# Moving a quantised feed-forward layer into the following attention's loop, and splitting the shared expert jobs of a mixture-of-experts layer

## The edit

The block of the quantised layer is gone. Its work for a batch becomes three phases (quantise, up, down) of the second attention's loop, ahead of the four phases that were there, so the loop starts three steps earlier. All of it goes through one PSUM bank (`ps_f`), in four pieces of 256 of the 1024 hidden columns; silu(g) is computed as g/2 times (1 + tanh(g/2)), one ScalarE function and two VectorE operations per piece. Rounding back to whole numbers moves from VectorE to GpSimd. To free that bank, two attention banks become one (`ps_mix`), and two SBUF tiles are overwritten in place. The weights of the second attention are loaded during the first; zeros for the DRAM buffers, the router's weights, the shared weights and the routed down weights (`w_down`) are loaded or written inside the loop. Among the experts' jobs, ten batches' shared jobs come first, then the 128 routed ones, then the last six batches' shared jobs; the sums are added between the last of these. The middle loop's prologue and the router's steps for the last batch are set to fewer jobs accordingly.

```diff
...
+            att = keep.attention
...
+            for dst, src in ((att.norms[:, :], w.norms), (att.w_k[:, :, :], w.k.rearrange("(k p) n -> p k n", p=P)),
+                             (att.w_v[:, :, :], w.v1.rearrange("(k p) n -> p k n", p=P)),
+                             (att.w_q[:, :, :], w.q.rearrange("(k p) n -> p k n", p=P))):
+                sp.dma_start(dst, src).then_inc(keep.attention_in, 16)
...
+            sp.wait_ge(keep.attention_in, 4 * 16)
...
-def layer0_ffn(nc, keep, w):
...
-                    act.activation(silu[:, :], ps_gate[:, :], ACT.Silu, scale=gate_scale[:, slot, 0:1]).then_inc(silu_ready, 1)
...
-def layer1_attention(nc, keep, w, shared_in):
+def middle_layers(nc, keep, w, shared_in, weights_in):
...
+        ps_f = bank("ps_f")
+        ps_f_bf = ps_f[:, :].bitcast(BF16)
...
+            return tuple(b if 0 <= b < NB else None for b in (i + 4, i + 3, i + 2, i + 1, i, i - 1, i - 2))
...
+            for i in range(-4, NB):
...
+                if b == 1:
+                    sp.dma_start(att.w_o[:, :, :], w.o.rearrange("(h p) n -> p h n", p=P)).then_inc(w_in, 16)
+                    for dst, src in ((r.w_r[:, :, :], w.router.rearrange("(k p) n -> p k n", p=P)), (r.earlier[:, :], w.earlier),
+                                     (r.numbers[:, :], w.numbers)):
+                        sp.dma_start(dst, src).then_inc(r.w_in, 16)
+                    sp.wait_ge(zeros_made, 2)
+                    for k in range(3):
+                        fill(k)
+                elif b == 2:
+                    for k in range(3, FILLS):
+                        fill(k)
+                elif b == 3:
+                    sp.dma_start(keep.shared_gu[:, :, :, :], w.gu[EXPERTS:].rearrange("e (k p) n -> p e k n", p=P)).then_inc(shared_in, 16)
+                elif b >= 4 and b % 2 == 0 and b // 2 - 2 < EXPERTS // GROUP_E:
+                    group = slice((b // 2 - 2) * GROUP_E, (b // 2 - 1) * GROUP_E)
+                    for k in range(2):
+                        sp.dma_start(keep.w_down[:, group, k, :],
+                                     w.down_e[group, k * FH:(k + 1) * FH, :].rearrange("e p n -> p e n")).then_inc(weights_in[b // 2 - 2], 16)
...
+            def gate_up(b, k):
+                pe.wait_ge(f_x_read, b + 1)
+                if k:
+                    pe.wait_ge(hidden_ready, 2 * (PIECES * b + k))
+                else:
+                    after(pe, f_done, b)
+                for o in range(2):
+                    for c in range(KD):
+                        mm = pe.matmul(ps_f[:, o * PIECE:(o + 1) * PIECE], x_int_t[:, c, :], w_gu[o][:, c, k * PIECE:(k + 1) * PIECE],
+                                       start=(c == 0), stop=(c == KD - 1))
+                mm.then_inc(gu_ready, 1)
...
+                    if g == 0 and up is not None:
+                        turn_quantised(up)
+                    if g == 1 and down is not None:
+                        turn_hidden(down)
+                    if g >= 2 and up is not None:
+                        gate_up(up, 2 * g - 4)
...
+                    if g == 1 and down is not None:
+                        come_down(down)
+                    if g >= 2 and up is not None:
+                        gate_up(up, 2 * g - 3)
...
+            def multiply(b, k):
+                dve.wait_ge(curve_ready, PIECES * b + k + 1)
+                dve.scalar_tensor_tensor(product[:, k % 2, :], curve[:, k % 2, :], 1.0, ps_f[:, 0:PIECE],
+                                         ALU.add, ALU.mult).then_inc(hidden_ready, 1)
+            def hide(b, k):
+                if k == 0:
+                    after(dve, h_int_ready, 2 * b)
+                dve.wait_ge(hidden_ready, 2 * (PIECES * b + k) + 1)
+                dve.scalar_tensor_tensor(hidden[:, k * PIECE:(k + 1) * PIECE], product[:, k % 2, :], gate_scale[:, b % 2, 0:1],
+                                         ps_f[:, PIECE:2 * PIECE], ALU.mult, ALU.mult).then_inc(hidden_ready, 1)
...
+                    if up is not None and g >= 2:
+                        multiply(up, 2 * g - 4)
+                    if up is not None and g == 2:
+                        hide(up, 0)
+                if up is not None:
+                    hide(up, 2)
                 if first is not None:
                     norm(first, GROUPS)
-                    if first + 1 < NB:
-                        normalise(first + 1)
+                if up is not None:
+                    multiply(up, 3)
+                if down is not None:
+                    normalise(down)
+                if up is not None:
+                    hide(up, 3)
+                if up is not None:
+                    hidden_scale(up, 0)
...
+            def curve_of(b, k):
+                act.wait_ge(gu_ready, PIECES * b + k + 1)
+                act.wait_ge(gates_ready, b + 1)
+                after(act, hidden_ready, 2 * (PIECES * b + k) - 3)
+                act.activation(curve[:, k % 2, :], ps_f[:, 0:PIECE], ACT.Tanh, scale=gate_scale[:, b % 2, 0:1]).then_inc(curve_ready, 1)
...
+        EARLY_BATCHES = 10
+        ROUTED = SHARED * EARLY_BATCHES
+        LATE = ROUTED + ROUTED_JOBS
...
+        def shared(s):
+            return s < ROUTED or s >= LATE
...
+            sp.wait_ge(gu_ready, LATE)
...
+            for b0, b1 in ((0, 4), (4, 8), (8, 12), (12, 14), (14, 16)):
+                sp.wait_ge(x_done, 2 * ((b0 // CHUNK) + 1))
+                if b1 > EARLY_BATCHES:
+                    sp.wait_ge(y_read, ROUTED_JOBS + b1)
+                sp.dma_start(out[b0:b1].rearrange("b p n -> p b n"), keep.x[:, b0:b1, :]).then_inc(out_done, 16)
+            sp.wait_ge(out_done, 5 * 16)
...
+            def add_sums(k):
+                chunk, a = k // 2, k % 2
+                part = slice(chunk * CHUNK, (chunk + 1) * CHUNK)
+                dve.wait_ge(rows_in[chunk], 16 * (ROUTED_JOBS // 4 + 2))
+                after(dve, x_done, k)
+                if chunk >= 2:
+                    dve.wait_ge(y_read, ROUTED_JOBS + (12, 12, 15, 16)[k - 4])
+                dve.tensor_tensor(keep.x[:, part, :], keep.x[:, part, :], sums[:, a, part, :], ALU.add).then_inc(x_done, 1)
...
+                if s >= JOBS + 3 - 2 * NB // CHUNK:
+                    add_sums(s - (JOBS + 3 - 2 * NB // CHUNK))
...
```

More of the change, by code:

```diff
@@ L909 @@
+PIECES = 4
+PIECE = F0 // PIECES
 HEADS1, GROUPS, HD1 = 16, 4, 128
@@ L1060, in layer1_attention @@
         w_q, w_k, w_v, w_o, norms, w_in = att.w_q, att.w_k, att.w_v, att.w_o, att.norms, keep.attention_in
+        w_scale, three, down_gate = keep.ffn.scale, keep.ffn.three, keep.ffn.down_gate
+        w_gu = [keep.ffn.ternary[:, k, :].rearrange("p (k f) -> p k f", k=KD) for k in range(2)]
+        w_d = keep.ffn.ternary[:, 2, :].rearrange("p (k n) -> p k n", k=KF)
+        f_xn = sb("f_xn", [P, D])
+        x_top = sb("x_top", [P, 1])
+        x_scale = sb("x_scale", [P, 2, 1])
+        x_inv = sb("x_inv", [P, 2, 1])
+        gate_scale = sb("gate_scale", [P, 2, 3])
+        x_int = sb("x_int", [P, D], BF16)
+        x_int_t = sb("x_int_t", [P, KD, P], BF16)
+        curve = sb("curve", [P, 2, PIECE])
+        product = sb("product", [P, 2, PIECE])
+        hidden = sb("hidden", [P, F0])
+        h_top = sb("h_top", [P, 1])
+        h_scale = sb("h_scale", [P, 2, 1])
+        h_inv = sb("h_inv", [P, 1])
+        h_mult = sb("h_mult", [P, 2, 1])
+        out_scale = sb("out_scale", [P, 2, 1])
+        h_int = sb("h_int", [P, F0], BF16)
+        h_int_t = sb("h_int_t", [P, KF, P], BF16)
+        f_stats = sb("f_stats", [P, 6])
+        empty = keep.empty
         k_weight = sb("k_weight", [P, 1])
@@ L1075, in layer1_attention @@
         sums_inv = sb("sums_inv", [P, 2, SHARE])
-        weights = sb("weights", [P, 2, SHARE, P])
         weights_t = sb("weights_t", [P, 2, WIDTH])
@@ new lines, in turn_hidden, with come_down @@
+            def turn_hidden(b):
+                pe.wait_ge(h_int_ready, 2 * (b + 1))
+                if b + 1 < NB:
+                    pe.wait_ge(f_x_read, b + 2)
+                for c in range(KF):
+                    mm = pe.transpose(ps_f_bf[:, c * P:(c + 1) * P], h_int[:, c * P:(c + 1) * P], keep.identity_bf[:, :])
+                mm.then_inc(h_turned, 1)
+            def come_down(b):
+                pe.wait_ge(h_read, b + 1)
+                for c in range(KF):
+                    mm = pe.matmul(ps_f[:, 0:D], h_int_t[:, c, :], w_d[:, c, :], start=(c == 0), stop=(c == KF - 1))
+                mm.then_inc(down_ready, 1)
@@ L1186, in turn_weights @@
                 pe.wait_ge(weights_ready, n + 1)
-                after(pe, w_t_ready, n)
+                after(pe, out_read, n)
                 for h in range(SHARE):
-                    mm = pe.transpose(ps_w[:, h * P:(h + 1) * P], weights[:, g % 2, h, :], keep.identity[:, :])
+                    mm = pe.transpose(ps_mix[:, h * P:(h + 1) * P], probs[:, g % 2, h, :], keep.identity[:, :])
                 mm.then_inc(w_turned, 1)
@@ L1200, in merge @@
```

(169 more changed lines are left out.)

424 lines of the change are left out of this document (116 added, 308 removed).

## What the kernel has to compute

```python
x = x + tanh(g_xattn[0]) * L0_xattn(layernorm(x), ctx, ctx)        # 16 heads of 8
x = x + tanh(g_ffn[0])   * L0_ffn(layernorm(x))                    # 256 -> 1024 -> 256
x = x + tanh(g_xattn[1]) * L1_xattn(layernorm(x), ctx)             # 16 heads of 128, 4 key groups
x = x + tanh(g_ffn[1])   * L1_ffn(layernorm(x))                    # 32 experts, top 6, and a shared one

def _qlinear(x, w):                       # used three times by L0_ffn
    wq, ws = _quant_weight(w)             # clip(round(w / mean|w|), -1, 1)
    xq, xs = _quant_act(x)                # round(x / s), s = max|x| of the token / 127 + eps
    return einsum('bsi,oi->bso', xq, wq) * xs * ws
gate = silu(_qlinear(x, w_gate)); up = _qlinear(x, w_up)
return _qlinear(gate * up, w_down)        # the end of L0_ffn

# L1_ffn: each token goes to its top 6 of 32 experts (up to a capacity), and through a shared one
g = einsum('ecd,edf->ecf', xe, w_gate); u = einsum('ecd,edf->ecf', xe, w_up)
ye = einsum('ecf,efd->ecd', silu(g) * u, w_down)
return y + silu(x2d @ ws_gate) * (x2d @ ws_up) @ ws_down
```

## Where the time went without the edit

| what | us |
|---|---|
| median of three runs (1470.09 to 1473.40) | 1472.91 |
| profiled execution, its own time | 1469.11 |
| span of its profile | 1467.2 |
| TensorE matmul busy | 1262.5 (86%) |
| VectorE busy | 824.0 (56%) |
| ScalarE busy | 637.6 (43%) |
| GpSimd busy | 548.6 (37%) |

### Profiler output for the unedited kernel

The page is one execution under the profiler, slowest core; times in us unless marked ns, Lnnn a source line. Parts: engine busy times, 40 slices in busy tenths (PEclk is TensorE's granted clock), DMA queues, the critical chain, the costliest instruction groups (busy, mean ns, idle before and its releaser), DMA issues. The chain is left out here.

```text
span 1467.2 us, 25345 instructions
## 1 busy us (share of the span) xinstructions
PE 1262.5 (86%) x7072; PEld 788.9 (54%) x7080; DVE 824.0 (56%) x2131; ACT 637.6 (43%) x1723; POOL 548.6 (37%) x671
## 2 busy tenths in 40 slices
PE   2699999894655499999999999997999999999992
PEld 1234444332332266666666666665777777777771
DVE  6888888834777246556555655654333334343433
ACT  2067666753544244444444444443333333333330
POOL 3344444311000212443433344342303565566552
PEclk9999999967788799999999999999999999999996
DMA  7344444306992100000000000000983666666667
GB/s 224 81 105 104 105 113 111 89 3 206 351 354 88 45 4 8 34 30 34 35 27 28 31 31 31 31 28 32 301 238 58 106 108 105 106 107 108 105 105 197
DMA packets 141066, 146.86 MB, mean 100 GB/s; under 512 B 13772, under 2 KB 133164, under 8 KB 140684
## 3 DMA queue, kind: packets, MB, share of 16 engines
q1 hardware_dynamic: 116875, 114.74, 27.4%
q0 software_dynamic: 24064, 30.57, 12.4%
HBM read 68.70 MB, written 76.16 MB: 99 GB/s over the span
## 5 line engine op out<-in xcount | busy, mean ns | idle before, releaser
L1779 POOL DMA_INDIRECT token_sums<-h_results,h_rows x128 | 198.2, 1548 | 185.1 <-DVE h_results L1758 125.4
L517 ACT ACTIVATE probs<-ps_prob 128x512 f32<-128x512 f32 x256 | 149.0, 597 | 94.3 <-PE ps_prob L287 92.2
L440 DVE TENSOR_REDUCE top<-ps_score 128x2 f32<-128x512 f32 x256 | 169.3, 684 | 18.1 <-PE ps_score L287 15.9
L1624 PE MATMUL h_ps_gu<-w_gu,h_x_t 128*128 x512 | 172.9, 459 | 0.0
L1637 ACT ACTIVATE h_act_gate<-h_ps_gu 128x176 f32<-128x176 f32 x160 | 50.8, 317 | 259.5 <-PE h_ps_gu L1624 259.5
L1743 DVE TENSOR_TENSOR h_h<-h_ps_gu,h_act_gate 128x176 f32<-128x176 f32 x160 | 54.7, 342 | 163.3 <-ACT h_act_gate L1637 163.2
L1613 PE MATMUL h_ps_y<-w_down,h_h_t 88*128 x512 | 134.5, 385 | 0.0
L1151 PE MATMUL g_ps_proj<-w_q,g_x_t 128*128 128x512 f32 x256 | 121.6, 597 | 0.8 <-ACT g_values L1403 0.8
L1204 PE MATMUL g_ps_x<-w_o,g_out_t 128*128 128x256 f32 x512 | 121.3, 380 | 0.7 <-ACT g_out_t L1417 0.7
L1624 PEld LDWEIGHTS h_ps_gu<-w_gu,h_x_t 128*128 128x128 f32 x512 | 95.5, 189 | 36.0 <-issue 0.6
L1034 POOL DMA_INDIRECT expert_rows<-r_xn,r_send_row x96 | 97.3, 1013 | 44.7 <-issue 24.0
(11 more groups left out here) (222 smaller groups left out, 2415.1 us busy)
## 6 DMA issues: line engine op xcount, KB each, us to landing
expert_rows<-empty SPq DMA_DIRECT2D x3, 6800.0 KB, 47.1
h_rows<-expert_rows SPq DMA_DIRECT2D x128, 136.0 KB, 2.6
stack_scratch<-parts SPq DMA_DIRECT2D x192, 64.0 KB, 2.1
w_gu<-in_d_gu SPq DMA_DIRECT2D x32, 352.0 KB
q_stack<-stack_scratch SPq DMA_DIRECT2D x32, 192.0 KB, 3.3
k_stack<-stack_scratch SPq DMA_DIRECT2D x32, 192.0 KB, 4.2
expert_rows<-empty SPq DMA_DIRECT2D x1, 5848.0 KB, 45.2
w_down<-in_d_down SPq DMA_DIRECT2D x32, 176.0 KB
```

The lines of the kernel that those rows point to most:

```text
L440: dve.tensor_reduce(top[:, b % 2, half, j, 2 * couple:2 * couple + 2], ps_score[j][:, :].rearrange("p (k n) -> p k n", k=2), AX, ALU.max). ...
L517: act.activation(probs[:, couple % 2, half, j], ps_prob[j][:, :].rearrange("p (k n) -> p k n", k=2), ACT.Exp, scale=float(HD0) ** -0.5).th ...
L1624: mm = pe.matmul(ps_gu[s % 2][:, 0:2 * FE].unsqueeze(1), x_t[:, (turns(s) - 1) % 2, k, :], up_weights(s, k), start=(k == 0), stop=(k == KE ...
L1779: pool.indirect_dma_start(keep.sums[n % 2][:, :], bass.IndirectOffsetOnAxis(ap=rows[:, n % ROWS_AHEAD, :].bitcast(U32)[:, ROW_TOKEN:ROW_TO ...
```

## Timing with the edit

Change in run time: -4.0%.

| what | before | after |
|---|---|---|
| median of four runs, us | 1471.5 (1464.1 to 1473.4) | 1408.14 (1405.23 to 1413.54) |
| after / before | | 0.9597, 95% interval 0.9568 to 0.9626 |
| profiled execution, its own time, us | 1469.11 | 1407.17 |
| span of its profile, us | 1467.2 | 1404.3 |
| TensorE matmul busy, us | 1262.5 | 1241.6 |

A forecast was written before the change was run, and what follows sets the result against it. TensorE was taken to bound the second attention's loop, with nothing full in the quantised layer. 104 us saved minus 80 minus 5 plus 15 gave 34 us saved: 1439 us, between 1405 and 1475.

The forecast's parts named there:

- The stage and the first attention step: Quantised layer's 137 us and the attention's first step of 34 us, 171 in all, become 67: 104 us saved.
- The four steps ahead of the loop: Three steps without attention and one with a batch's projections: 4, 16, 20 and 27 us, a piece taking about 2 us.
- The loop: Second attention's loop: thirteen steps each lengthened by about 6 us by the layer's work, giving 80 us back.
- TensorE's part: Layer's TensorE work added to each loop step: 3.7 us a batch at full clock.
- The waits: In the loop, VectorE's fixed order makes TensorE wait for the one bank: 2.5 us a step.
- The start: First attention: the attention weights queue ahead of its scratch writes, 5 us lost.
- The tail: Kernel's end: fetching and adding sums now runs beside shared jobs, 15 us saved of a 34 us tail.
- its way to the other side: Loop steps delayed 9.5 us instead of 6, early sums stall late shared jobs: 1498 us; chance of slower 0.10.
- Silu by tanh: Layer's pieces: tanh at about 0.4 us and two VectorE operations of about 0.4 us each.

## Looking back

### Why the prediction was right, and which terms were off

The prediction was 1439 us with a range from 1405 to 1475; the kernel took 1408.14 us, faster as forecast, 3 us above the lower end. The main cause is that the quantised layer, a stage of 137 us in which no engine was full, now runs inside the second attention's loop, whose TensorE work covers its waits: 103.3 us go ahead of the loop and 68.1 come back in it, 35.2 us net. The second cause is the end: 22.8 us, because fetching and adding the expert sums runs beside the last shared jobs.

- **The stage and the first attention step, forecast 171 us becoming 67, 104 saved.** Right: 103.3 us saved, but the sum fits better than its parts. The four steps ahead of the loop were put at 4, 16, 20 and 27 us; the second took about 11 and the last 30.0, and a piece (256 of the 1024 hidden columns) took 2.65 us instead of about 2, 1.6 of it waiting. That these errors cancel is luck. Also, up to 12 of the 103.3 us are not the layer's: before, TensorE stood idle for 8.4 and 5.2 us at the border between the blocks and at the attention's start, and now for 1.3; the forecast had no such term of its own, and no run takes this part alone. With the rewritten layer run for all batches ahead of the attention the kernel took 1644.63 us, 21.4 us a batch at a granted clock of 0.50, and the attention's step was 32.6 us. That rules out that the rewriting is quicker by itself: the old block took 8.6 us a batch.
- **The loop, forecast 13 steps of 6 us, 80 us lost.** Right in kind, too large by 12 us. The steady step (one batch) grew by 5.1 us, from 32.2 to 37.4. TensorE's part was well sized: forecast 3.7 us, measured 3.6 (34.7 busy a step against 31.1). The waits were put at 2.5 us and measured 1.5 (2.6 us idle a step against 1.1). Of their cause the forecast had one half: VectorE's fixed order, making TensorE wait for the one PSUM bank. The bank is only where the wait shows. With nothing reading the bank between pieces the step stayed at 37.36 us, and the 15 us that TensorE had waited for it in twelve steps moved to the turn of the normalised queries, which also waits for VectorE. With one VectorE operation less a piece the step fell to 36.47; with half of the gate and up matmuls out only half of their time came back (36.96). So these waits are VectorE's. In its order the second piece's tanh is waited for, 2.4 us in one step, ahead of the softmax weights and norms; whether that order or the added operations weigh more was not told apart. With that operation gone a step still had 0.9 us more idle time than before the change; the trace names the norm of the last queries for it, and it was not taken apart further.
- **The start, forecast 5 us lost to the attention's weights in the queue.** This step failed. The first score matmul did come 4.3 us later (41.9 against 37.6 us), but the first probability matmul came at 71.0 us before and 71.1 after, so the delay was taken up. The first attention even ended 5.3 us earlier, 331.2 against 336.6; in six other kernels with the same first attention, one profile each, its end lay between 330.0 and 338.6 us, so this difference cannot be put down to the change.
- **The tail, forecast 15 us saved.** Right in kind, too small by 8 us. The forecast took off about half of the 28 us that stood behind the last matmul and gives no reason for leaving the rest; its way to the other side had the early sums hold up the late jobs. They did not: the jobs' stretch is 413 us before and 412 after, and the 28 us became 6. With all shared jobs first again the kernel took 1431.07 us, 23 us more than the kernel after.
- **Silu by tanh** was priced at the run time of its instructions alone, without loads of ScalarE's function tables. That held: the loop has none. With silu's own function in its place the kernel took 1456.19 us: four table loads of 1.28 us in each loop step lengthened the step by 3.6 us and ate most of the gain.

The errors of 12 us (loop), 10 (start) and 8 (tail) all went the same way; that is why the time lies near the lower bound, and 5 of the 10 us are the first attention's earlier end, which the change does not explain. The forecast for the other side, 9.5 us a step and stalled late jobs, made worse the two terms that were already put too unfavourably.

### What to carry to other kernels

A stage that is slow because its batches wait on chains between engines can be worth hiding inside a loop that one engine bounds, even in a form that is more than twice as slow by itself (here 21.4 us a batch against 8.6): what counted here is the busy time that it added to the bounding engine, 3.6 us a step, plus 1.5 us of waits for the others. When TensorE is seen to wait for a buffer, the buffer need not be the reason: follow the engine that frees it back to what it waited for, since taking the wait away can move it whole to the next semaphore. Independent work kept for the end can cover the round trip of a last reduction, here for 23 us.

### What the runs showed of the hardware

GpSimd's rounding is slow: a 128x512 subtraction from 32-bit to 16-bit took 1.5 us, where VectorE took 0.69 us for 128x1024 in the kernel before. In the loop TensorE hardly waits for it, but where the layer runs without the attention's matmuls a wait of 5.7 us ends with it, once in the kernel after and in each batch where the layer was run ahead. The line is the loop's of the kernel after:

```profile
L1414 POOL TENSOR_SCALAR g_h_int<-g_hidden 128x512 bf16<-128x512 f32 x24 | 36.1, 1505 | 28.7 <-ACT g_hidden L1316 28.7
```

A change of ScalarE's function table cost its load of 1.28 us and little else on that engine: in the run with silu's function the load began 0.01 us after the instruction ahead of it had ended, and the next one 0.02 us after the load.
